# Second attention of a two-layer transformer kernel: ScalarE normalises the fourth batch later in the pipeline's filling

## What was changed

The step `normalise` is split in two for the filling: `normalise_ahead` does batches 0 to 2, `normalise_fourth` batch 3. In ScalarE's list for the filling the first stands where `normalise` stood, at the head; the second stands behind the factors and both exponentials and ahead of `values`. The condition is settled when the program is written out, so no instruction is added. The list for turns 0 to 16 and the lists of the other engines stay as they are.

```diff
+            def normalise_ahead(b):
+                if b.k < 3:
+                    normalise(b)
+
+            def normalise_fourth(b):
+                if b.k == 3:
+                    normalise(b)
...
-                [("L", normalise), ("A", modulate), ("A", queries_keys), ("A", factors), ("X", exps(0)), ("X", exps(1)),
-                 ("X", values)])
+                [("L", normalise_ahead), ("A", modulate), ("A", queries_keys), ("A", factors), ("X", exps(0)),
+                 ("X", exps(1)), ("L", normalise_fourth), ("X", values)])
```

## The program it belongs to

```python
h = _layernorm(x, axis=-1) * (1 + ca) + sa
x = x + ga * _L1_attn_ref(h, ...)
...
def _L1_attn_ref(x, qkv_w, ...):
    qkv = x @ qkv_w.T + qkv_b
    q, k, v = heads(jnp.split(qkv, 3, axis=-1))
    qs = jnp.einsum('bhnd,od->bhno', q, scale_embed)
    for i, o in enumerate(OFFSETS):
        qk = jnp.einsum('bhnd,bhnd->bhn', q, _shift(k, o))
        lg = qk * inv * (1.0 + qs[..., i]) + pos_bias[i][None, :, None]
        lg = jnp.where(pos[None, None, :] >= o, lg, NEG)
    p = jax.nn.softmax(logits, axis=-1)
    for i, o in enumerate(OFFSETS):
        out = out + p[..., i][..., None] * _shift(v, o)
    out = out * if_gain
    gate = jax.nn.sigmoid(x @ gate_w.T + gate_b)
    return out_flat * gate @ out_w.T + out_b
```

## The kernel as it stood

| | us |
|---|---|
| median of 3 runs (lowest, highest) | 1217.44 (1210.31, 1221.06) |
| the profiled execution's own time | 1219.37 |
| span of the profiled execution, first to last instruction | 1217.6 |
| busy: PE, DVE, ACT, POOL | 1043.6, 798.5, 590.9, 536.8 |
| first and last normalisation of the second attention | 753.8, 1007.2 |

### Profiler output for the unedited kernel

One profiled execution on the slowest core, in us unless ns is written; L12 is line 12 of the kernel. 1 busy time (PEld: TensorE's weight loads), 2 busy tenths in 40 slices (PEclk: granted clock), 3 DMA queues, 4 the chain that ended last, 5 costly groups with the idle time before them and its releaser, 6 DMA issues. The chain is left out here.

```text
span 1217.6 us, 24889 instructions
## 1 busy us (share of the span) xinstructions
PE 1043.6 (86%) x9246; PEld 618.1 (51%) x9293; DVE 798.5 (66%) x1847; ACT 590.9 (49%) x1141; POOL 536.8 (44%) x679
## 2 busy tenths in 40 slices
PE   3768779999999999999999996499999999865496
PEld 2324344444444444444444443378888888754342
DVE  4446566777866867667555653479989998863322
ACT  0124455555555555454554443267757866452232
POOL 4535645666557556544454444422222222035244
PEclk9998799999999999999999998569989999875698
DMA  4695455454355354442332230732232323011322
GB/s 130 170 201 107 89 131 119 107 118 131 66 138 132 91 113 110 119 106 63 103 126 80 75 116 10 228 107 80 89 100 87 93 90 106 2 53 53 107 88 77
DMA packets 89558, 125.14 MB, mean 103 GB/s; under 512 B 10376, under 2 KB 58300, under 8 KB 85728
## 3 DMA queue, kind: packets, MB, share of 16 engines
q1 hardware_dynamic: 68032, 85.98, 28.1%
q10 hardware_dynamic: 19872, 34.61, 9.5%
q0 software_dynamic: 1536, 2.96, 0.8%
HBM read 91.58 MB, written 31.73 MB: 101 GB/s over the span
## 5 line engine op out<-in xcount | busy, mean ns | idle before, releaser
L547 POOL TENSOR_TENSOR a_gw<-a_half,a_wb 128x512 f32<-128x512 f32 x128 | 162.8, 1272 | 246.7 <-ACT a_half L634 207.1
L589 ACT ACTIVATE a_pr<-ps 128x512 f32<-128x512 f32 x192 | 114.3, 597 | 125.7 <-PE ps L718 123.1
L1007 DVE TENSOR_REDUCE a_nmax<-ps 128x2 f32<-128x512 f32 (+1 forms) x192 | 130.9, 686 | 64.2 <-PE ps L729 64.1
L853 PE MATMUL ps<-a_e_hT,e_wg 128*128 128x512 f32 x272 | 147.7, 625 | 0.3 <-ACT a_th L636 0.3
L1154 DVE SCALAR_TENSOR_TENSOR a_up<-a_th,ps 128x512 f32<-128x512 f32 x136 | 92.8, 682 | 83.9 <-PE ps L866 80.9
L866 PE MATMUL ps<-a_e_hT,e_wu 128*128 128x512 f32 x272 | 144.8, 614 | 0.0
L875 PE MATMUL ps<-a_hm,e_wd 128*128 128x512 f32 x272 | 143.6, 610 | 0.6 <-DVE a_hm L1166 0.6
L634 ACT ACTIVATE a_half<-ps 128x512 f32<-128x512 f32 x136 | 80.9, 595 | 107.1 <-PE ps L853 107.1
L1166 DVE TENSOR_TENSOR a_hm<-a_up,a_gw 128x512 f32<-128x512 f32 x128 | 111.9, 874 | 1.9 <-POOL a_gw L547 0.6
L718 PE MATMUL ps<-a_qs,a_ks 51*128 51x256 bf16 (+1 forms) x512 | 77.9, 254 | 15.0 <-DVE a_nmax L1007 7.4
L518 POOL TENSOR_SCALAR_AFFINE_SELECT a_pr<-a_pr 128x512 f32<-128x512 f32 x128 | 87.1, 705 | 0.0
(11 more groups left out here) (304 smaller groups left out, 2160.1 us busy)
## 6 DMA issues: line engine op xcount, KB each, us to landing
a_wb<-e_wT_d ACTq DMA_DIRECT2D x128, 256.0 KB, 3.2
a_gw<-a_gd_d SPq DMA_DIRECT2D x16, 1024.0 KB, 4.8
a_qs<-a_terms_d SPq DMA_DIRECT2D x32, 384.0 KB, 5.5
a_ks<-a_terms_d SPq DMA_DIRECT2D x32, 384.0 KB, 6.6
a_gd_d<-a_gc SPq DMA_DIRECT2D x64, 132.0 KB, 2.2
a_terms_d<-a_parts SPq DMA_DIRECT2D x32, 192.0 KB, 2.2
a_terms_d<-a_parts SPq DMA_DIRECT2D x32, 128.0 KB, 2.6
a_terms_d<-a_parts SPq DMA_DIRECT2D x32, 64.0 KB, 2.5
```

What stands on the lines that cost most here:

```text
L547: nc.gpsimd.tensor_tensor(gw[:, par], half[:, par], wb[:, (u - 1) % RING], ALU.mult).then_inc(weighted, 1)
L589: nc.scalar.activation(dst, src, ACT.Exp).then_inc(exp_done, 1)
L853: nc.tensor.matmul(ps[:, G_BANK, :], wg[:, u, :], e_hT[:, c.k % 2, :], start=True, stop=True).then_inc(gates_full, 1)
L1007: nc.vector.tensor_reduce(dst, src, AX_X, ALU.max, negate=True).then_inc(m_read, 1)
```

## On the chip

Faster: a run takes 0.56% less time than it did.

The changed kernel takes 1213.77 us (median of 21 runs, 1201.77 to 1231.91); the kernel before, run beside it, 1223.57 us (21 runs, 1210.31 to 1234.28). The ratio is 0.9944 with a 95% interval of 0.9916 to 0.9972, some 6.9 us. The forecast was 1209.9 / 1217.44 = 0.9938, and "within 1%".

The account below looks back on a forecast made before the run. Bound in the filling: ScalarE's normalisation of batch 3, not needed yet, stands ahead of batch 2's modulation. Of 10.65 us gained, GpSimd's products leave 7.53; other terms nothing: 1217.44 - 7.53 = 1209.9 us, range 1203 to 1217.

Parts of the forecast that it names:

- The string that is cut: Filling, ScalarE's modulation of batch 2 to the scores of batch 1: starts when tokens are turned, 10.65 us earlier.
- What is late next: Head sums of batch 1 wait for GpSimd's products, 3.01 us behind the scores; 7.53 of 10.65 us are left.
- The first rival: The whole 10.65 us arrive, if GpSimd's products aren't behind the moments: 1206.8 us; chance 0.06.
- The moved step: ScalarE's normalisation of batch 3, 0.88 us, keeps its time and costs nothing, covered by 8.46 us of waiting for the windows.
- SyncE: Batch 2's issues follow the expert weights' issues; `gw` lands at 795.95 with 13.37 us of cover; cost taken as nothing.
- VectorE beside GpSimd: Logits and products of batch 1 side by side: 0 to 0.06 us on VectorE, 0.04 on GpSimd; taken as nothing.
- The clock: TensorE's rise from 0.50 to 1.00, near 807.5, moves with the work; late by T us costs at most T/2.
- the second rival: The clock rises before the head sums of batch 1, giving 2.22 us more: 1207.7 us; chance 0.08.
- the fourth rival: The gap before the head sums keeps the clock low one batch more, up to 16.30 us longer: 1226.2; chance 0.07.
- The range for the loop: Full pipeline: three falls of the clock more or fewer, 1.34 us each, 4.0 us either way, spanning 1205.9 to 1213.9.
- A sign of being wrong that came up: Wrong if the distance from batch 1's far logits to the end of the stage grew by what was gained.

Follow-up runs that it names:

- the swap: In the filling, GpSimd makes the products of batch 1 ahead of batch 3's reciprocal root, on the changed kernel: ratio 0.9859, distance to the far logits 38.58 us.
- the later products: One more unused GpSimd product (128x2048) ahead of the products of batch 1, on the changed kernel: ratio 0.9981, distance 46.24 us.
- the swap alone: GpSimd's products of batch 1 ahead of batch 3's reciprocal root, on the kernel before: ratio 0.9953 in one session, 1.0035 in a second.
- the run with both: Changed kernel with GpSimd's products of batch 1 ahead of batch 3's reciprocal root, and two unused matmuls behind TensorE's factors of batch 2: ratio 0.9898.

## Looking back

### Why the prediction was right

- **The string that is cut**: forecast 10.65 us for the scores, measured 10.63. Right, down to the waits that it named (17.80 us for the shift and 11.28 us for the modulation, both 0.66 after).
- **What is late next**: GpSimd's products in front of the head sums, forecast a gap of 3.05 us and a gain of 7.53, measured 3.15 and 7.44. That it was the products, and they alone, the swap (38.58) and the later products (4.44 for 4.53) show. The first rival, that all of 10.65 arrive, failed for the reason given.
- **The moved step**: nothing, as forecast, and even ahead of the exponentials it costs nothing. The row of the normalisation shows ScalarE idle for 0.66 us before it: the exponentials were done before the shift was there.
- **SyncE**: the transfers of batch 2 were issued behind the last expert weights, as forecast, and took longer amid them (the DMA engines' mean busy share was 0.97 from 788 to 791 us; before, it had been 0.29 from 794 to 798). I had put this at nothing. The timeline of SyncE's issues after the change, answering:

```profile
787.81 0.43 SPq L1806 DMA_DIRECT2D e_b<-L_ffn_b_dram  x1
788.28 1.92 SPq L1791 DMA_DIRECT2D a_gd_d<-a_gc  x4
795.04 0.38 SPq L1795 DMA_DIRECT2D a_gw<-a_gd_d  x1
```

From the first issue to the load of `gw` it is 6.76 us where it was 4.98. The 13.37 us of cover swallowed the 1.78; VectorE's logits of batch 2 show no wait for it.
- **VectorE beside GpSimd**: 3.68 us for the logits against 3.65 alone, 3.05 against 3.03 for the products: within the bounds.
- **The clock**: it rose when the work came to the turns of batch 0, and the head sums, behind 3.15 us without a matmul, kept their 4.42 us at half clock: the second rival failed. The windows after the change:

```profile
801.00:802.00 1.00, 1.00 (x7) 1.00 (x6) 1.00 (x1) 0.65 (x2) 0.93 (x1) 0.50 0.00 0
802.00:804.00 2.00, 2.00 (x12) 1.92 (x11) 1.97 (x2) 1.95 (x4) 0.00 (x0) 0.69 0.00 0
```

The clock is 0.50 until 802 and 0.69 in the mean from 802 to 804, so it rose at about 803.2, 5.6 us behind the start of the windows where it had been 4.6. Of the fourth rival, a whole batch at half clock, 1 us came. It was hidden: VectorE's next logits came after 13.79 us, 13.78 before.
- **The range for the loop was too narrow.** I allowed three falls of the clock more or fewer, 4.0 us either way, from eight falls seen in a single profile. The slope, 1.34 us for a fall of some 3 us, was about right (0.48 a us); their number was not: ten profiles spread from 242.56 to 264.13 us. The result lay in the range partly by luck. The 1217.44 that I started from was the median of three runs, and the longer series moved it up by 6.13 us, to 1223.57; the medians then lay 9.80 us apart and not 7.53. So the 1209.9 missed 1213.77 by 3.9 us: 6.1 too low by where it started, less 2.3 because the medians lay further apart. What the forecast got right is the distance, 7.53 us forecast and 7.44 measured. The ratio, 0.9944 for a forecast of 0.9938, agrees within its interval, and the swap alone shows that totals here can differ by 0.8% from one session to the next.
- **A sign of being wrong that came up.** I had named as one that the distance from the far logits of batch 1 to the end of the stage grows by what was gained. In the profiled execution the loop grew by 258.68 - 242.56 = 16.12 us, twice the gain. The kernel before, against itself, grew by 11.08 us with no change at all, so a single profile can't carry this sign; I had taken it for steadier than it is.

### What to carry to other kernels

In the filling of a hand-written pipeline, look at each engine's list for steps of a far batch that stand ahead of steps of a near one: what is hidden in the full pipeline is bare there. Follow such a string to its end before counting the gain; here the next engine in the row, whose list had the same inversion, kept 3 of 10.6 us until its list was mended too, and mending that one alone made the filling longer. Where a loop's time wanders by more than the edit can give, measure the edited place by distances between instructions in the trace, and let totals only bear it out.

### What the runs showed of the hardware that I had not expected

- TensorE's clock: two matmuls of 128x512 without use, in a gap, brought the granted clock from 0.50 to 1.00 ahead of the scores of batch 1, where unbroken matmuls, mostly the head sums of batch 0, had left it at 0.50 (4.00 of 4.00 us busy from 774 to 778). With three more of them behind the scores it fell again at about 794.4, within head sums that ran without a break from 792.48; in the run with both it stayed at 1.00 through them. The Trainium skill ("TensorE: Matmul & The Clock Gate", Part 1) ties the release to sustained activity. The rise in this run agrees with that; the rows of batch 0 and the fall within busy head sums don't. What makes the difference between the two stretches was not tried.
- VectorE's biases (two operands in SBUF) took 4.67 us beside GpSimd's products and 2.51 alone, and the products 4.09 for 3.03; the logits, with one operand in PSUM, took 3.68 beside the same products and 3.65 alone. The Trainium skill ("GPSIMD Engine Reference", Key points) says that GpSimd shares its SBUF interfaces with VectorE and that instructions with two SBUF inputs contend; the price here is 1.9 times on one side and 1.35 on the other. From the start of the products to the end of the biases it took 782.68 + 4.67 - 782.09 = 5.26 us, and one after the other they would have taken 2.51 + 3.03 = 5.54: running them side by side gained next to nothing.
